# Gate diagonals of the first attention in 64x64 TensorE tiles, with the even and the difference bias side by side

**Trace summary.** The page is one execution under the profiler, slowest core; times in us unless marked ns, Lnnn a source line. Parts: engine busy times, 40 slices in busy tenths (PEclk is TensorE's granted clock), DMA queues, the critical chain, the costliest instruction groups (busy, mean ns, idle before and its releaser), DMA issues. The chain is left out here.

```text
span 1020.9 us, 19920 instructions; the slowest of 8 cores (1009.9 to 1020.9 us)
## 1 busy us (share of the span) xinstructions
PE 873.6 (86%) x7356; PEld 367.0 (36%) x7356; DVE 738.1 (72%) x1652; ACT 641.9 (63%) x817; POOL 450.2 (44%) x470
## 2 busy tenths in 40 slices
PE   3974979999999999999988466686999999999862
PEld 1552223333333333333322353332444444442441
DVE  4645678888887878787854696658877788773186
ACT  2345569998989898989877123332666656666511
POOL 7235747676767766676667300145111121222100
PEclk9877579999999999999999878575999999998976
DMA  7288845493836272632140510532234313302021
GB/s 169 30 245 207 145 80 102 85 146 91 129 91 124 50 126 47 111 67 55 43 99 3 175 42 0 135 64 87 35 52 116 69 24 53 53 15 60 13 86 42
DMA packets 69376, 85.84 MB, mean 84 GB/s; under 512 B 22802, under 2 KB 42178, under 8 KB 69055
## 3 DMA queue, kind: packets, MB, share of 16 engines
q1 hardware_dynamic: 65119, 80.89, 38.8%
q10 hardware_dynamic: 3664, 3.41, 1.2%
q0 software_dynamic: 496, 0.26, 0.1%
HBM read 61.62 MB, written 21.77 MB: 82 GB/s over the span
## 5 line engine op out<-in xcount | busy, mean ns | idle before, releaser
L1291 POOL TENSOR_TENSOR Anear<-Agates,tabs 128x484 f32<-128x484 f32 (+2 forms) x256 | 240.9, 943 | 137.0 <-DVE Asc L1462 133.8
L1357 ACT ACTIVATE Aprob<-Asc 128x1024 f32<-128x1024 f32 x256 | 260.9, 1020 | 13.1 <-DVE Asc L1462 11.7
L1462 DVE TENSOR_TENSOR Asc<-Asc,Anear 128x484 f32<-128x484 f32 (+2 forms) x256 | 155.8, 608 | 85.0 <-PE Asc L1531 81.0
L1392 DVE TENSOR_REDUCE Cmx<-Cmp 128x1 f32<-128x512 f32 (+3 forms) x276 | 173.5, 659 | 46.1 <-PE Cmp L1609 31.5
L1357 ACT ACTIVATE Cprob<-Csc 128x1024 f32<-128x1024 f32 (+4 forms) x176 | 150.1, 870 | 84.8 <-PE Csc L1523 84.4
L1334 ACT ACTIVATE Aabove<-Amp 128x512 f32<-128x512 f32 x230 | 137.5, 598 | 52.1 <-PE Amp L1558 31.6
L1652 PE MATMUL Aop<-Aprob,values 128*17 128x256 f32 x2048 | 159.7, 385 | 6.7 <-ACT Aprob L1357 6.0
L1388 DVE CUSTOM_DVE_ANT_0 Aabove<-Amp,Aabove 128x512 f32<-128x512 f32 x230 | 157.3, 684 | 6.8 <-PE Amp L1576 4.8
L1263 POOL TENSOR_SCALAR_AFFINE_SELECT Cprob<-Cprob 128x512 f32<-128x512 f32 x64 | 40.8, 637 | 205.3 <-ACT Cprob L1357 205.2
L1541 PE MATMUL Amp<-tabsb,item 128*128 128x242 bf16 (+2 forms) x460 | 87.9, 265 | 16.9 <-POOL item L1271 14.0
L1531 PE MATMUL Asc<-AQA,AKA 115*128 115x512 bf16 (+9 forms) x440 | 97.5, 325 | 2.3 <-ACT Aprob L1357 2.0
(11 more groups left out here) (263 smaller groups left out, 1221.3 us busy)
## 6 DMA issues: line engine op xcount, KB each, us to landing
Agates<-gate SPq DMA_DIRECT2D x16, 1024.0 KB, 8.3
AQA<-q SPq DMA_DIRECT2D x35, 128.0 KB
o<-group_out SPq DMA_DIRECT2D x64, 64.0 KB, 2.1
item<-o SPq DMA_DIRECT2D x4, 1024.0 KB, 5.1
tabs<-skew SPq DMA_DIRECT2D x32, 121.0 KB, 6.1
AKA<-k SPq DMA_DIRECT2D x30, 128.0 KB
CQA<-q SPq DMA_DIRECT2D x30, 128.0 KB
q<-parts SPq DMA_DIRECT2D x4, 768.0 KB, 8.3
```

The source lines that it names most:

```text
L1291: pool.tensor_tensor(near[:, u % 2, 0:hi - lo], gates[:, g, lo:hi], tabs[:, hg * G + g, place], ALU.mult).then_inc(s_prod, 1)
L1357: act.activation(prob[:, j % 2, heads[0]:heads[-1] + 1, lo:], score_view(u, heads, lo), ACT.Exp).then_inc(s_exp, 1)
L1392: vec.reduce_max(mx[:, n % 2, lo // BANK, heads[0]:heads[-1] + 1, i], max_bank(n, u)[:, 0:len(heads) * (hi - lo)].rearrange("p (g c) -> p ...
L1462: vec.tensor_tensor(sc[:, u % 2, lo:hi], sc[:, u % 2, lo:hi], near[:, u % 2, 0:hi - lo], ALU.add).then_inc(s_near, 1)
```

**Old kernel.**

| | us |
|---|---|
| three runs | 1019.60, 1018.74, 1105.26; median 1019.6 |
| profiled execution | 1022.68; slowest core 6, span 1020.9 |
| spans of the 8 cores | 1009.9 to 1020.9 |
| TensorE matmuls busy | 873.6 (86%) |
| VectorE / ScalarE / GpSimd busy | 738.1 (72%) / 641.9 (63%) / 450.2 (44%) |

**Reference program.**

```python
# x: 16 x 1024 x 256; 16 heads of 16 channels
x = x + attn_a(layernorm(x))      # gated relative position bias
x = x + ffn_int8(layernorm(x))
x = x + attn_b(layernorm(x))      # causal, 4 key heads
x = x + ffn_int8(layernorm(x))

# attn_a
buckets = bucket(k - q)           # saturates at a distance of 179
pos_bias = rel_embed[buckets].T   # head x 1024 x 1024
gates = sigmoid((h @ gru_W.T + gru_b).reshape(..., 2, 4).sum(-1))
gate_out = gate_a * (gate_b * gru_const - 1) + 2   # one per head and query
scores = q @ k.T * 0.25 + gate_out * pos_bias
out = softmax(scores) @ v @ Wo.T + bo
```

**Change tried.** The 128 rows of the diagonal are folded: each query's gate stands once for the difference (partitions 0 to 63) and once for the even keys (64 to 127), in 64x64 diagonals. Each bias product of 128x128 becomes two of 64x64, and the four of a unit lie on the four quadrants of the array. The products behind them keep their 64x128 tiles. The table holds even values and differences as separate, contiguous rows; the gates get to the other half of the partitions by two small transfers for each sequence. In `pair_scores` the next unit's difference bias now comes ahead of the wait for the even bank, and its difference product ahead of the even product. In the front one rounding buffer is used in place.

```diff
@@ front: table rows, gates
+                def swap_gates(b):
+                    sp.wait_ge(s_gp, GATE * (b + 1))
+                    sp.dma_start(gall[HALF:, b, 0], gall[0:HALF, b, 0]).then_inc(s_swapped, 16)
+                    sp.dma_start(gall[0:HALF, b, 1], gall[HALF:, b, 1]).then_inc(s_swapped, 16)
...
-                    pool.tensor_copy(gall[:, b], z[:, 3]).then_inc(s_gp, 1)
+                    pool.tensor_copy(gall[:, b], z[:, 3].unsqueeze(1).to_broadcast([P, 2, NT, H])).then_inc(s_gp, 1)
...
+        if way == 0:
+            for first in range(0, P, 2 * STRIP):
+                for parity in range(2):
+                    rows = skew[0][first // HALF, heads, parity, 0:STRIP * (PAIRS - 1)]
+                    begin = (OFFSET - first - (HALF if first < HALF else 0)) // 2 - parity
+                    sp.dma_start(tabsb[first + parity:first + 2 * STRIP:2, heads, :],
+                                 rows.rearrange("h (r w) -> r h w", w=PAIRS - 1)[:, :, begin:begin + NEAR_PAIRS]
+                                 ).then_inc(bf16_tables_in[hg], 16)
+            return
@@ attention: diagonals (GpSimd)
-                    gate = gall[:, b, t, hg * G:(hg + 1) * G].unsqueeze(2).to_broadcast([P, G, P])
-                    pool.tensor_tensor(DGB[:, t], ident[:].unsqueeze(1).to_broadcast([P, G, P]), gate,
+                    gate = gall[:, b, :, t, hg * G:(hg + 1) * G].rearrange("p k g -> p g k").unsqueeze(3).to_broadcast([P, G, 2, HALF])
+                    pool.tensor_tensor(DGB[:, t].rearrange("p g (k c) -> p g k c", k=2),
+                                       ident_half[:].unsqueeze(1).unsqueeze(1).to_broadcast([P, G, 2, HALF]), gate,
                                        ALU.mult).then_inc(s_dgb, 1)
@@ attention: bias and unit (TensorE)
+                def row_tile(bank, lo, hi, rows, weights, moving, opens):
+
+                    for half in range(2):
+                        out = slice(half * HALF, (half + 1) * HALF)
+                        x = pe.matmul(bank[out, lo:hi], weights[:, out], moving[half], start=opens, stop=True,
+                                      tile_position=(rows, half * HALF), skip_group_check=True)
+                    return x
...
                 def bias(bank, i, g, hg, odd):
 
                     c0, c1 = max(0, P * i - BEFORE), min(N, P * (i + 1) + BEFORE)
-                    at = c0 - P * i + BEFORE
-                    head = hg * G + g
-                    pe.matmul(bank[:, c0 // 2:c1 // 2], DGB[:, i, g, :], tabsb[:, head, at + odd:at + c1 - c0:2],
-                              start=True, stop=True, skip_group_check=True)
+                    rows = 0 if odd else HALF
+                    row = slice(rows, rows + HALF)
+                    table = tabsb[row, hg * G + g, :]
+                    moving = []
+                    for half in range(2):
+                        at = (c0 - P * i + BEFORE + (HALF if half == 0 else 0)) // 2
+                        moving.append(table[:, at:at + (c1 - c0) // 2])
+                    row_tile(bank, c0 // 2, c1 // 2, rows, DGB[row, i, g, :], moving, True)
...
                 def pair_scores(n, hg, u):
 
                     i, (g,), *_ = todo_m[u]
+                    at = n % SETS
+                    even = pair_banks(n, u)[0]
+                    if u + 1 < MU:
+                        difference_bias(n, hg, u + 1)
                     if done_before(n, u) > -MAX_0:
                         pe.wait_ge(s_max, MAX_0 + done_before(n, u))
-                    at = n % SETS
-                    even = pair_banks(n, u)[0]
                     bias(even, i, g, hg, 0)
                     if u + 1 < MU:
-                        difference_bias(n, hg, u + 1)
+                        differences(n, u + 1)
                     split = min(N, P * (i + 1) + BEFORE)
                     for c0, c1, rows in ((0, split, WIDE_SH_ROW), (split, N, K_FAR)):
                         if c0 < c1:
                             x = pe.matmul(even[:, c0 // 2:c1 // 2], QA[at][EVEN_ROW:rows, g, i * P:(i + 1) * P],
                                           KA[at][EVEN_ROW:rows, g, c0:c1:2], start=False, stop=True, skip_group_check=True)
                     x.then_inc(s_max_mm, 1)
-                    if u + 1 < MU:
-                        differences(n, u + 1)
-                    elif 0 < n < last - 1:
+                    if u + 1 == MU and 0 < n < last - 1:
                         first_differences(n + 1, (hg + 1) % HG)
```

More of the change, by code:

```diff
@@ L48 @@
 STRIP = 16
+HALF = P // 2
+PAIRS = (RELW - 1) // 2
+NEAR_PAIRS = (NEAR + HALF) // 2
 QSLOT = (0, 0, 1, 2, 0, 1)
@@ L124, in dram @@
         return nc.dram_tensor(name, shape, dt).ap()
-    skew = (dram("skew_bf16", (H, STRIP * RELW), BF16), dram("skew", (H, STRIP * RELW), F32))
+    skew = (dram("skew_bf16", (2, H, 2, STRIP * PAIRS), BF16), dram("skew", (H, STRIP * RELW), F32))
     far_rows = dram("far_rows", (6, H, N), BF16)
@@ L156, in build_kernel @@
         with ExitStack() as first:
-            gall = first.enter_context(nc.sbuf_tensor("gall", [P, B, NT, H], F32))
+            gall = first.enter_context(nc.sbuf_tensor("gall", [P, B, 2, NT, H], F32))
             tabs = first.enter_context(nc.sbuf_tensor("tabs", [P, H, NEAR], F32))
-            tabsb = first.enter_context(nc.sbuf_tensor("tabsb", [P, H, NEAR + 2], BF16))
+            tabsb = first.enter_context(nc.sbuf_tensor("tabsb", [P, H, NEAR_PAIRS], BF16))
             tables_in = [[life.enter_context(nc.semaphore(f"{name}_in{hg}")) for hg in range(HG)]
@@ L291, in load_table @@
         heads = slice(hg * G, (hg + 1) * G)
-        dst, landed, columns = ((tabsb, bf16_tables_in[hg], NEAR + 1), (tabs, f32_tables_in[hg], NEAR))[way]
-        skewed = skew[way][heads, 0:STRIP * (RELW - 1)].rearrange("h (r w) -> r h w", w=RELW - 1)
+        if way == 0:
[7 more added lines that the diff above has]
+            return
+        skewed = skew[1][heads, 0:STRIP * (RELW - 1)].rearrange("h (r w) -> r h w", w=RELW - 1)
         for first in range(0, P, STRIP):
-            sp.dma_start(dst[first:first + STRIP, heads, 0:columns],
-                         skewed[:, :, OFFSET - first:OFFSET - first + columns]).then_inc(landed, 16)
+            sp.dma_start(tabs[first:first + STRIP, heads, :],
+                         skewed[:, :, OFFSET - first:OFFSET - first + NEAR]).then_inc(f32_tables_in[hg], 16)
     with nc.cleanup_on_exit(), ExitStack() as ctx:
@@ L310, in front_a @@
         onehot = sb("onehot", [BUCKETS, 2, RELW], F32)
-        row_plain = sb("row_plain", [H, RELW], F32)
-        row_pairs = [sb(f"row_pairs{n}", [H, RELW], BF16) for n in range(2)]
+        row_evens = [sb(f"row_evens{n}", [H, PAIRS], BF16) for n in range(2)]
+        row_differences = [sb(f"row_differences{n}", [H, PAIRS], BF16) for n in range(2)]
         row_f32 = sb("row_f32", [H, RELW], F32)
@@ L320, in front_a @@
         wscale = sb("wscale", [P, 2, KE], F32)
-        wround = sb("wround", [P, 2, KE, E], F32)
+        wround = sb("wround", [P, KE, E], F32)
         wquant = sb("wquant", [P, KE, E], BF16)
@@ L344, in front_a @@
         zero = rest[0:6 * H, 0]
+        row_plain = rest[0:H, 1, 0:RELW]
         gexp = sb("gexp", [P, NT, 2, H], F32)
@@ L412, in front_a @@
         s_cut = sem("low_part")
+        s_swapped = sem("gate_halves_swapped")
         with nc.Block() as block:
@@ L426, in store_strips @@
                     sp.wait_ge(s_pairs, 2)
[L427 to L430, removed]
+                    for kind, rows in enumerate((row_differences, row_evens)):
+                        for parity, row in enumerate(rows):
+                            strip = skew[0][kind, :, parity].rearrange("h (r w) -> h r w", w=PAIRS)
+                            sp.dma_start(strip, row[:].unsqueeze(1).to_broadcast([H, STRIP, PAIRS])).then_inc(s_strip, 16)
                 def load_first_group():
@@ L487, in _ @@
                 sp.dma_start(rs[:], rs_row.rearrange("(o n) -> o n", o=1).broadcast_to([P, E])).then_inc(s_rs_in, 16)
-                sp.wait_ge(s_strip, 48)
+                sp.wait_ge(s_strip, 80)
                 load_table(sp, 0, 0)
@@ L493, in _ @@
                     store_qk(b, 1)
+                    swap_gates(b)
                     store_gates(b)
@@ L503, in _ @@
                 sp.wait_ge(s_rs_in, 16)
+                sp.wait_ge(s_swapped, 32 * B)
                 wait_gates_stored(sp, B - 1)
@@ L610, in quantise_weights @@
                     for t in range(KE):
-                        step(v.tensor_scalar(wround[:, 0, t, :], w[:, t, :], wscale[:, 1, t:t + 1], ROUND, ALU.mult, ALU.add), s_w)
-                    step(v.tensor_scalar(wround[:, 1], wround[:, 0], ROUND + QMAX, ROUND - QMAX, ALU.min, ALU.max), s_w)
-                    step(v.tensor_scalar(wquant[:], wround[:, 1], ROUND, None, ALU.subtract), s_w)
+                        step(v.tensor_scalar(wround[:, t, :], w[:, t, :], wscale[:, 1, t:t + 1], ROUND, ALU.mult, ALU.add), s_w)
```

(21 more changed lines are left out.)

**Estimate beforehand.** It took TensorE's never idle stream in the first attention as the bound. Per unit -0.09 + 0.11 us plus a few hundredths gave 4 to 9 us more; with 2 us back from the order and under 1 us of front, 1023 us, range 999 to 1037.

**Outcome.** Slower: a run takes 0.68% more time than it did.

| | before | changed |
|---|---|---|
| median of five runs, us | 1020.14 | 1025.22 |
| ratio, with its 95% interval | | 1.0068 (1.0041 to 1.0095) |
| profiled execution, us | 1022.68 | 1024.52 |
| spans of the 8 cores, us | 1009.9 to 1020.9, mean 1015.5 | 1013.8 to 1022.8, mean 1018.5 |
| TensorE matmuls busy, us | 873.6 | 872.8 |

Two of the five runs of before (1105.26 and 1068.88) and, further down, the two longest of the kernel with the bias issued twice were disturbed, with a lower granted clock, and lie outside the ratios and the means over runs.

What follows compares the result with a forecast made beforehand.

Steps and rivals of the forecast that it cites:

- TensorE's stream of a unit sets the pace: First attention: TensorE is never idle, so the length of its stream for one unit counts, 1.64 us, about 224 units.
- The bias goes from two passes to one, -0.09 us: Bias products of a unit: four side by side take away one pass of 153 to 242 columns, 0.09 us on the mean.
- A fourth shape costs 0.11 us, as the others do: Each unit on TensorE: the added 64x64 shape brings one more step between tile shapes, each about 0.10 to 0.12 us.
- The rival, that 64x64 to 64x128 on the same rows is free: Step behind the bias costs nothing: units 0.09 us shorter, 20 us in all, about 1000 us; faster by over 2% had 0.12.
- In all 0.02 to 0.04 us more a unit, 4 to 9 us: Sum per unit: -0.09 + 0.11 us, plus a few hundredths for twice as many bias instructions, over about 224 units.
- The new order gives 2 us back: Difference bias before the even bank's wait, difference product before the even one: shortens some of VectorE's 19.1 us waits, by 2 us.
- The front costs under 1 us: Front, ahead of the attention: the added copies and transfers are small, under 1 us.

**Why the forecast held: a saved pass paid for a fourth change of tile shape.**

The change took a pass of 0.09 us out of each unit and the kernel still went from 1020.1 to 1025.2 us. The main cause is that the four 64x64 products bring TensorE one more change of tile shape per unit, and one costs what the pass did: the slot of the bias fell by 0.07 us and the slot ahead of it grew by 0.09. With the products behind the bias cut into 64x64 too, so that the change behind it is gone, the distance from the first bias product to the products fell from 0.23 to 0.12 us and the kernel to 1007.4 us; 10.9 us of that drop lie in the steady units of six groups, the rest mostly in the stretches ahead of them, where the granted clock was higher too. What makes the changed kernel longer, and not only as long, lies outside the steady units: by the profiled executions the first bias product starts 1.7 us later, and the opening, the stretch in which the score blocks of group 0 run, takes 1.6 us more, mostly at half clock.

**TensorE's stream of a unit sets the pace.** Right. Before, it was busy 49.74 of 50 us at full clock, and an extra pass of bias columns came back whole: 0.089 us a unit, for 0.089 us of columns.

**The bias goes from two passes to one, -0.09 us.** Right. Four products issued twice cost one more pass, so four side by side are one pass. The maxima of the first group (group 0), which have no score blocks and sums between their units, show it without the extra shape change. Before, it went from 128x128 to 64x128 and back; now from 64x64 to 64x128 and back. TensorE at half clock (1.2 GHz; the granted clock is the third figure from the end of the first line), before, on core 6:

```profile
100.00:120.00 20.00, 19.23 (x93) 4.90 (x93) 13.67 (x38) 10.75 (x18) 18.69 (x14) 0.50 0.96 178
...
111.46 0.38 PE L1541 MATMUL Asc<-tabsb,item 128*128 128x242 bf16 x1
...
112.53 0.38 PE L1541 MATMUL Aop<-tabsb,item 128*128 128x242 bf16 x1
```

and changed, on core 5:

```profile
110.00:120.00 10.00, 10.00 (x84) 3.02 (x80) 8.26 (x23) 6.97 (x12) 9.88 (x7) 0.50 1.07 157
...
118.36 0.41 PE L1564 MATMUL Amp<-tabsb,item 64*64 64x242 bf16 x2
...
119.25 0.41 PE L1564 MATMUL Asc<-tabsb,item 64*64 64x242 bf16 x2
```

The unit went from 1.07 to 0.89 us, 0.18 less, nearly the 0.20 us of 242 columns at 1.2 GHz. With two shape changes per unit on both sides, the pass is saved; with three against four, it is not.

**A fourth shape costs 0.11 us, as the others do.** Right: 0.23 - 0.12 = 0.11 us behind the bias, and 0.54 - 0.45 = 0.09 ahead of it. The Trainium skill, "TensorEngine Tiling (Array Packing)", Key Properties, says that a change of tiling mode, unlike a change of tile, drains TensorE; the trace agrees in that a change takes time, about 0.1 us. The rival, that 64x64 to 64x128 on the same rows is free and the kernel comes down to about 1000 us, fell with the same slot.

**In all 0.02 to 0.04 us more a unit, 4 to 9 us, with something in it for twice as many bias instructions.** Too high. With the tiles in place and the old order of a unit, six groups took 322.6 us for 320.0: 2.6 / 192 = 0.014 us a unit.

**The new order gives 2 us back.** Right: 2.1 us over six groups with the tiles in place. Put alone into the kernel before, it gave 2.5 us there and brought the kernel to 1017.4 us (ratio 0.9970, 0.9956 to 0.9983).

**The front costs under 1 us.** This step failed in what the traces show. The first bias product starts 1.7 us later on the mean of the cores (103.3 for 101.7; three more kernels with the whole new front have 102.6 to 103.4), and at 108.1 us for 102.6 on core 5, which ended last. There GpSimd has ended its work of the front 0.7 us earlier than before, but waits longer for the front to end, before

```profile
101.43 3.03 POOL L1271 TENSOR_TENSOR item<-ident,gall 128x512 bf16<-128x512 f32 x3 [4.27 <-POOLq L298]
```

and changed

```profile
106.49 0.32 POOL L1329 TENSOR_TENSOR Aident_half<-ident 128x64 f32<-128x64 f32 x1 [10.04 <-POOLq L309]
```

SyncE's queue is late on that core from early on. It asks for the scales of the int8 product, which stand ahead of the tables' loads, before at

```profile
52.46 0.35 SPq L487 DMA_DIRECT2D rs<-rs_row  x1
```

and changed at

```profile
56.58 0.34 SPq L505 DMA_DIRECT2D rs<-rs_row  x1
```

That alone does not set the start: on core 0 the same request comes 7.9 us later (45.66 for 37.74) and the first bias product only 0.4. The added transfers are not enough to explain it either: put alone into the kernel before, they left it at 1020.0 us, with the first bias product 0.5 us later. What makes the rest of the 1.7 us stays open; the tables' new transfers and the strips' shorter rows weren't tried alone.

**Missed altogether: the granted clock in group 0 and the opening.** Core 0 had been granted 0.93 in 110:120 and 1.00 in 140:150; with the change it was granted 0.50 and 0.57, after 30 us (100:130) in which TensorE streamed at half clock without a gap. The opening took 1.6 to 2.6 us more on the six cores whose clock rose late and nothing on the two others. In 110:120 all 8 cores were at 0.50 in every kernel that mixes 64x64 bias tiles with 64x128 products: the changed one, the one with the bias issued twice and the one with the old order. The mean was 0.77 before, 0.83 with the new order alone, 0.76 with the added transfers of the front alone, and 0.95 with the same front and bias but all products in 64x64. So the low clock goes with the mixture of tiles and not with the order or the front. What in the mixture the clock follows was not tested.

So that the total was near is in part luck. The forecast was 3 us more; the medians show 5.1 and the mean span of the profiled executions 3.0. The steady groups, on which the forecast put nearly all of its loss, add 0.5 us; the start and the opening, of which it put one under 1 us and did not name the other, add 3.3; group 0, the last sums and the rest take 0.8 off.

**What to carry to other kernels.**

Count the changes of tile shape around a product before cutting it into tiles: here one cost about 0.11 us at 2.4 GHz, as much as 260 columns, so here a saving of one short pass would have paid only with neighbours of the same shape. The distance between starts shows it, also in the slot ahead of the product that was changed. Test two halves of a change apart: here a reordering that was worth 3 us by itself hid part of what the tiles cost; without it the changed kernel took 1027.6 us.

**What the runs showed that was not expected.**

- 64x64 tiles for all products of the maxima put 512 columns through four quadrants in the same slot as two 64x128 tiles (0.34 us, 300.50 to 300.84, for 0.33), although twice as many products are issued: their number did not count here.
- With all products of the maxima in 64x64, of the 19 us that the missing shape change should give over six groups 10.9 arrived. TensorE is then at 48.87 of 50 us and ScalarE at 46.37, and units of 1.55 us stand beside longer ones (1.61 on the mean): other engines now hold TensorE up in places. Which, was not followed further.
- Removing TensorE work in group 0 did not shorten it where the clock had been high: 35.9 to 36.9 us before on the six cores with the clock at 0.75 to 0.96 in 110:120, 37.1 now at 0.50; on the two cores at 0.50 before (5 and 6) it fell from 40.5 to 37.1.
